# Attention scores computed twice from stacked halves of Q and K, decays of the scan held in PSUM, and all scan inputs made on GpSimd

### What does this kernel compute?

```python
# B, S, D = 4, 256, 256; 16 heads of 16; state of 16; d_inner 256
x = x + attn0(layernorm(x))        # ternary weights, 8-bit rows, causal softmax
x = x + xattn0(ctx, layernorm(x))  # selective scan over 256 steps
x = x + ffn0(layernorm(x)); x = x + attn1(...); x = x + cross1(...); x = x + moe1(...)

# attn0, per sequence and head
attn = einsum('bhsd,bhtd->bhst', q, k) / sqrt(16)
attn = softmax(where(causal, attn, -1e30)); out = einsum('bhst,bhtd->bhsd', attn, v)

# xattn0, for each of the 256 steps, for 4 x 256 channels and 16 states
dA = exp(dt[..., None] * A)
state = state * dA + (dt * u)[..., None] * b[:, None, :]
y = einsum('bdn,bn->bd', state, c)
```

### What was edited?

- The decays of one scan step are written by ACT into two PSUM banks (one buffer, 1024 columns, the first column of each sequence left at zero), and the scan reads them there. Before, they lay in SBUF in two buffers of 1028 columns. `decay(m)` may now start only when scan m-1 has ended.
- Both halves of every state's scan input are made by POOL, two steps ahead, from a row of B that a DMA broadcasts to 128 partitions. DVE makes none, and PE and ACT no longer make B rows.
- Q and K are split into a high part (float32r, on ACT) and the rest (on POOL), stored to DRAM, and loaded again by 12 DMAs for two pairs of heads as stacks of 128 rows, four stacks in a ring. One pass over such a stack holds all products of the parts. `key_rows` and the parity masks are gone.
- Scores are computed twice: once as [query, key] for the row maxima alone, five pairs of heads ahead (`LEAD`), and once as [key, query], with the maxima subtracted by small products, so that ACT's exponentials need no transpose and no copy. The maxima of four pairs are turned into rows in three dependent steps between PE and ACT (`max_rows`, `max_parts`), in PSUM bank 0, which the second half of a pair's scores also uses.
- DVE's order is scan, two row maxima of one pair, read-out. Five pairs' maxima stand ahead of the first scan.

```diff
+        decays = ctx.enter_context(nc.psum_tensor("decays", [P, 1024], F32))
+        bank += [decays[:, 0:512], decays[:, 512:1024]]
...
-        DBP = q_words[:, 0:2 * KD * SEG].rearrange("p (g l) -> p g l", l=SEG)
-        BROW = q_words[:, 2 * KD * SEG:2 * KD * SEG + 512]
+        BROW = q_words.rearrange("p (a n) -> p a n", a=2)
...
+        QHI = XN[:].rearrange("p t e -> p (t e)").bitcast(F32R).rearrange("p (k n) -> p k n", k=KD)
+        KHI = PRT[:].bitcast(F32R).rearrange("p (k n) -> p k n", k=KD)
+        QLO, KLO = QK[:, 0].bitcast(F32R), QK[:, 1].bitcast(F32R)
...
+        DBU = scan_mem[:, 0:2 * KD * 2 * S].rearrange("p (a n) -> p a n", a=2)
+        scratch = DA[:].rearrange("p a g l -> p (a g l)")
+        ST = scratch[:, 0:KD * 2 * S].rearrange("p (g l) -> p g l", l=S)
+        QSR = [w[:].rearrange("p (a u j q) -> p a u j q", a=2, u=2, j=2)[:, a] for w in (
+            QST0, over("QST1", "QK", [P, 2 * GP * S], F32R)) for a in range(2)]
+        KSR = [w[:].rearrange("p (a u n) -> p a u n", a=2, u=2)[:, a] for w in (
+            over("KST0", "sqj", [P, GP * S], F32R), over("KST1", "DA", [P, GP * S], F32R, KD * 2 * S)) for a in range(2)]
...
+            def split_out(c, n, tile, part):
+                sp.dma_start(parts[n].rearrange("(k p) w t -> w p k t", k=KD)[part, :, :, c * 512:c * 512 + 512],
+                             tile[:, :, c * 512:c * 512 + 512]).then_inc(ev("parts%d" % c), 16)
+            def b_row(i):
+                if i >= 2:
+                    sp.wait_ge(ev("dbu"), 2 * (i - 1))
+                sp.dma_start(BROW[:, i % 2, :], rows_b[i:i + 1, :].broadcast_to([P, TOK])
+                             ).then_inc(ev("brow%d" % (i % 2)), 16)
+            def stacks(v):
+                if v >= 4:
+                    sp.wait_ge(ev("st_mm"), 4 * (v - 3))
+                b, us = v // 4, slice(2 * (v % 4), 2 * (v % 4) + 2)
+                q, k = (parts[n].rearrange("(u j d) w t -> j (d w) u t", j=2, d=HD)[:, :, us, b * S:(b + 1) * S]
+                        for n in range(2))
+                for j in range(2):
+                    for rep in range(2):
+                        row = 64 * j + 32 * rep
+                        sp.dma_start(QSR[v % 4][row:row + 32, :, j, :].bitcast(F32), q[j]
+                                     ).then_inc(ev("stack%d" % (v % 2)), 16)
+                        for w in range(2):
+                            sp.dma_start(KSR[v % 4][row + w:row + 32:2, :, :].bitcast(F32), k[j, rep::2]
+                                         ).then_inc(ev("stack%d" % (v % 2)), 16)
+            b_row(0)
+            b_row(1)
+            for c in range(2):
+                sp.wait_ge(ev("hi"), 4 * c + 2)
+                split_out(c, 0, QHI.bitcast(F32), 0)
+                sp.wait_ge(ev("lo"), 4 * c + 2)
+                split_out(c, 0, QT, 1)
+                sp.wait_ge(ev("hi"), 4 * c + 4)
+                split_out(c, 1, KHI.bitcast(F32), 0)
+                sp.wait_ge(ev("lo"), 4 * c + 4)
+                split_out(c, 1, KT, 1)
+                sp.wait_ge(ev("parts%d" % c), 16 * 4)
+                sp.wait_ge(ev("zero"), c + 1)
+                if c == 1:
+                    sp.wait_ge(ev("dt_sum"), KD)
+                stacks(2 * c)
+                stacks(2 * c + 1)
+            for s in range(0, 2 * NS, 2):
+                if s // 2 + 2 < NS:
+                    b_row(s // 2 + 2)
+                if s // 2 + 4 < NPAIR // 2:
+                    stacks(s // 2 + 4)
...
+            def low_parts(c, hi, raw, dst, n):
                 cs = slice(c * 512, c * 512 + 512)
                 for k in range(KD):
-                    pool.wait_ge(ev("q_raw"), 2 * c + k + 1)
-                    own(pool.tensor_scalar(QTO[:, k, cs], QT[:, k, cs], own_[:, 7:8], 1.0, ALU.mult, ALU.mult))
-                    pool.tensor_scalar(QT[:, k, cs], QT[:, k, cs], own_[:, 6:7], 1.0, ALU.mult, ALU.mult
-                                       ).then_inc(ev("q_out0"), 1)
-                pool.wait_ge(ev("sbc"), c + 1)
-                for k in range(KD):
-                    pool.wait_ge(ev("k_raw"), 2 * c + k + 1)
-                    pool.tensor_tensor(KT[:, k, cs], KT[:, k, cs], SBC[:, cs], ALU.mult).then_inc(ev("k_out"), 1)
-            def scan_inputs(i):
-                pool.wait_ge(ev("brow"), i + 1)
-                pool.wait_ge(ev("scan"), CREDIT + 2 * i)
+                    pool.wait_ge(ev("hi"), 4 * c + n + k + 1)
+                    pool.tensor_tensor(dst[:, k, cs], raw[:, k, cs], hi[:, k, cs].bitcast(F32), ALU.subtract
+                                       ).then_inc(ev("lo"), 1)
+            for c in range(2):
+                low_parts(c, QHI, QT, QLO, 0)
+                low_parts(c, KHI, KT, KLO, 2)
+            def scan_inputs(m):
+                i, half = m // 2, m % 2
+                if half == 0:
+                    pool.wait_ge(ev("brow%d" % (i % 2)), 16 * (i // 2 + 1))
+                if m >= 2:
+                    pool.wait_ge(ev("scan"), CREDIT + m - 1)
+                cs = slice(half * 512, half * 512 + 512)
                 pool.tensor_tensor(
-                    DBP[:, :, 1:].rearrange("p (k b) l -> p k b l", k=KD),
-                    DTU[:, :, 512:].rearrange("p k (b l) -> p k b l", b=2),
-                    BROW.rearrange("p (b l) -> p b l", b=2).unsqueeze(1).broadcast_to([P, KD, 2, S]), ALU.mult
-                ).then_inc(ev("dbu_p"), 1)
+                    DBU[:, half].rearrange("p (k n) -> p k n", k=KD), DTU[:, :, cs],
+                    BROW[:, i % 2, cs].unsqueeze(1).broadcast_to([P, KD, 512]), ALU.mult
+                ).then_inc(ev("dbu"), 1)
...
-            def key_rows(n):
-                b, hp = n // (H // 2), n % (H // 2)
-                if n >= KEYS:
-                    pool.wait_ge(ev("s_mm0"), CREDIT + 2 * (n - KEYS) + 2)
-                pool.tensor_scalar(KM[:, hp % KEYS, :], KT[:, hp // KEYS, b * S:(b + 1) * S],
-                                   own_[:, 8 + hp % KEYS:9 + hp % KEYS], 1.0, ALU.mult, ALU.mult
-                                   ).then_inc(ev("k_out"), 1)
...
+            for m in range(2 * NS):
+                sum_states(m)
+                if m + 2 < 2 * NS:
+                    scan_inputs(m + 2)
...
+            def high_parts(c):
+                cs = slice(c * 512, c * 512 + 512)
+                for n, dst, raw in ((0, QHI, QT), (2, KHI, KT)):
+                    for k in range(KD):
+                        act.wait_ge(ev("qk_raw"), 4 * c + n + k + 1)
+                        act.activation(dst[:, k, cs], raw[:, k, cs], ACT.Copy).then_inc(ev("hi"), 1)
+            act.wait_ge(ev("rows_b"), 32)
+            high_parts(0)
+            high_parts(1)
...
             def decay(m):
-                half = m % 2
-                act.wait_ge(ev("scan"), CREDIT + m - 1)
-                act.wait_ge(ev("dt_ready"), 3)
+                half, i = m % 2, m // 2
+                act.wait_ge(ev("scan"), CREDIT + m)
                 for k in range(KD):
-                    ins = act.activation(DA[:, half, 2 * k:2 * k + 2, 1:],
-                                         DT[:, k, half * 512:half * 512 + 512].rearrange("p (b l) -> p b l", b=2),
-                                         ACT.Exp, scale=A2[:, k, m // 2:m // 2 + 1])
+                    ins = act.activation(DAP[:, 2 * k:2 * k + 2, 1:],
+                                         DT[:, k, half * 512:half * 512 + 512].rearrange("p (b l) -> p b l", b=2)[:, :, 1:],
+                                         ACT.Exp, scale=A2[:, k, i:i + 1])
                 ins.then_inc(ev("da"), 1)
...
+            def max_parts(g, j):
+                if j == 0:
+                    act.wait_ge(ev("mx"), GP * (g + 1))
+                    act.activation(MXR[:, :, :, 0:2 * GP], MX[:].unsqueeze(2).broadcast_to([P, 2, 3, 2 * GP]), ACT.Copy
+                                   ).then_inc(ev("mr"), 1)
+                act.wait_ge(ev("t_mm"), 3 * g + j + 1)
+                act.activation(MR[0:96, g % 2, :], bank[0][0:96, 0:2 * P], ACT.Copy).then_inc(ev("mr"), 1)
+            def exponentials(s):
+                act.wait_ge(ev("st_mm"), 2 * s + 1)
+                if s >= 2:
+                    act.wait_ge(ev("o_mm"), s - 1)
+                act.activation(PX[:, s % 2, 0:2 * S], bank[KT0_BANK][:], ACT.Exp).then_inc(ev("exp0"), 1)
+                act.wait_ge(ev("st_mm"), 2 * s + 2)
+                act.activation(PX[:, s % 2, 2 * S:3 * S], bank[KT1_BANK][:, 0:2 * P], ACT.Exp).then_inc(ev("exp0"), 1)
             for i in range(4):
                 values_out(i)
+            act.wait_ge(ev("dt_sum"), KD)
+            act.wait_ge(ev("a_neg"), 1)
+            decay(0)
+            for j in range(3):
+                max_parts(0, j)
+            act.wait_ge(ev("parts1"), 16 * 4)
+            for s in range(NPAIR):
+                turnover = s % GP == GP - 1 and s // GP + 1 < NGRP
+                if turnover:
+                    max_parts(s // GP + 1, 0)
+                exponentials(s)
```

(223 more changed lines are left out.)

211 lines of the change are left out of this document (62 added, 149 removed).

### Where does the old version spend its time?

One profiled execution on the slowest core, in us unless ns is written; L12 is line 12 of the kernel. 1 busy time (PEld: TensorE's weight loads), 2 busy tenths in 40 slices (PEclk: granted clock), 3 DMA queues, 4 the chain that ended last, 5 costly groups with the idle time before them and its releaser, 6 DMA issues.

```text
span 487.7 us, 6271 instructions; the slowest of 8 cores (481.2 to 487.7 us)
## 1 busy us (share of the span) xinstructions
PE 388.3 (80%) x2107; PEld 292.7 (60%) x2107; DVE 384.3 (79%) x626; ACT 261.5 (54%) x577; POOL 222.4 (46%) x157
## 2 busy tenths in 40 slices
PE   5998577778987777677777619688868999899997
PEld 2443366666876666565666405457645978786675
DVE  2789779999999999999999997889997232553422
ACT  2749576554666555656555113879943532572321
POOL 8256987767766666776675570005810000000000
PEclk9889969777777878889988567889999878899999
DMA  8600000000000000000002200220077824000000
GB/s 231 220 1 1 0 0 1 1 0 1 1 2 0 0 2 0 1 0 2 0 1 64 111 0 0 88 87 0 0 233 210 270 66 172 1 1 1 0 1 11
DMA packets 4178, 21.75 MB, mean 45 GB/s; under 512 B 681, under 2 KB 1714, under 8 KB 2866
## 3 DMA queue, kind: packets, MB, share of 16 engines
q1 hardware_dynamic: 4146, 21.35, 13.6%
HBM read 21.22 MB, written 0.13 MB: 44 GB/s over the span
## 4 chain that ended last, share of the span: by engine, by line
DVE 50%; PE 31%; issue 7%; ACT 5%; POOL 4%; DMA 2%; SPq 0%; DVEq 0%; ACTq 0%; POOLq 0%
PE bank L1220 27%; DVE scan_mem L947 25%; DVE PROD L956 7%; DVE mx L929 4%; DVE XN L840 2%; DMA CTXP<-ctxT_dram 2%; POOL QK L387 1%; POOL QTO L380 1%; DVE stats L814 1%; ACT UD L673 1%; DVE rm L1062 1%; ACT PROD L642 1%; POOL QK L381 1%; PE bank L1564 1%; DVE XN L1037 1%
## 5 line engine op out<-in xcount | busy, mean ns | idle before, releaser
L404 POOL TENSOR_TENSOR Y<-Y,PROD 128x1024 f32<-128x1024 f32 x32 | 75.5, 2360 | 30.5 <-DVE PROD L956 30.5
L553 ACT ACTIVATE PR<-bank,mx 128x256 f32<-128x256 f32 (+1 forms) x128 | 46.9, 420 | 60.3 <-DVE mx L929 60.3
L947 DVE TENSOR_TENSOR_SCAN scan_mem<-DA,QTC 128x1028 f32<-128x1028 f32 x16 | 68.4, 4276 | 0.1
L1220 PE MATMUL bank<-BC,SEL 128*128 128x512 bf16 x64 | 28.6, 449 | 40.9 <-DVE PROD L956 37.6
L1220 PEld LDWEIGHTS bank<-ATTN,PT 128*128 128x128 f32 x384 | 55.4, 216 | 7.5 <-issue 7.2
L947 DVE TENSOR_TENSOR_SCAN scan_mem<-DA,scan_mem 128x1028 f32<-128x1028 f32 x16 | 59.5, 3719 | 0.0
L1220 PE MATMUL bank<-ATTN,PT 128*128 128x17 f32 x384 | 54.0, 268 | 6.2 <-DVE XN L966 6.2
L393 POOL TENSOR_TENSOR QTC<-DTU,QTC 128x1024 f32<-128x1024 f32 x16 | 37.8, 2363 | 34.6 <-DVE scan_mem L947 34.5
L1220 PE MATMUL bank<-sqj,QK 128*128 128x256 f32 (+1 forms) x128 | 40.0, 401 | 7.6 <-ACT PR L553 7.4
L562 ACT ACTIVATE PT<-bank 128x256 f32<-128x256 f32 x64 | 31.4, 491 | 27.1 <-PE bank L1355 26.8
L572 ACT ACTIVATE DA<-UD,A 128x512 f32<-128x512 f32 x64 | 42.8, 726 | 4.4 <-POOL DTU L423 4.4
(11 more groups left out here) (304 smaller groups left out, 858.3 us busy)
## 6 DMA issues: line engine op xcount, KB each, us to landing
WEA<-we_dram SPq DMA_DIRECT2D x4, 768.0 KB, 9.4
QK<-wkv_dram SPq DMA_DIRECT2D x1, 2048.0 KB, 7.6
WQ<-wq_dram SPq DMA_DIRECT2D x1, 2048.0 KB, 8.2
UD<-wo_dram SPq DMA_DIRECT2D x1, 2048.0 KB, 8.4
X<-x_dram SPq DMA_DIRECT2D x1, 1024.0 KB, 7.2
QK<-w_dram SPq DMA_DIRECT2D x1, 1024.0 KB, 11.0
CF<-cf_dram SPq DMA_DIRECT2D x1, 1024.0 KB, 12.0
CP<-cp_dram SPq DMA_DIRECT2D x1, 1024.0 KB, 15.0
```

Source lines behind the costliest of these rows:

```text
L404: pool.tensor_tensor(ys, ys, PROD[:, m % 2].rearrange("p (k b) l -> p k (b l)", k=KD), ALU.add).then_inc(ev("y_acc"), 1)
L553: ins = act.activation(PR[:, u % 2, j, 0:nk * P], sbank[:, j * S:j * S + nk * P], ACT.Exp, bias=mx[:, u % 4, j:j + 1])
L947: dve.tensor_tensor_scan(ST.rearrange("p g l -> p (g l)"), DA[:, m % 2].rearrange("p g l -> p (g l)"), (DBU, DBP)[m % 2].rearrange("p g l ...
L1220: return pe.matmul(o, l, r, start=start, stop=stop)
```

### What were the times without the change?

| | us |
|---|---|
| time, median of 3 (lowest, highest) | 488.13 (486.76, 496.15) |
| span of the profiled execution (slowest of 8 cores) | 487.7 |
| spans of the other cores | 481.2 to 484.8 |
| PE busy in it | 388.3 (80%) |
| DVE busy | 384.3 (79%) |
| ACT busy | 261.5 (54%) |
| POOL busy | 222.4 (46%) |
| granted PE clock, mean of this core | 0.858 of full speed |

### What did the forecast say?

DVE was taken as the bound, POOL just below. Steps of 176 us, 5 for writing out attention, 12 for changes of group and 6 for PE gave a 199 us loop; 488 - 15 + 10 = 483, taken as 482 us, range 466 to 501.

### What happened to the run time?

The kernel now needs 12.9% more time.

The changed kernel took 549.19 us (median of 5, 549.01 to 552.24) against 488.13 us (median of 5, 486.76 to 496.15) for the kernel before: a ratio of 1.129, with a 95% interval of 1.124 to 1.134. It is slower by 61 us. Measured again on another chip, where the kernel before took 502.50 us, it was 1.125 of it. In the profiled executions of the changed kernel and its variants the part behind the last scan took 211 to 214 us on some cores and 223 to 230 us on others, at a granted clock of 0.75 to 0.81 in much of it where the first had 0.93 to 1.00, so the experiments' times are compared only with the kernel before on the same chip, and their loops by the starts of the scans.

A forecast was written before the change was run, and what follows sets the result against it.

The forecast's parts named there:

- 15 us less for the loop: Loop of 32 scan steps: it becomes about 199 us, 15 less, with DVE's scan inputs gone and scans shorter.
- 10 us more for the start: Ahead of the first scan: storing parts and loading stacks and B rows loses 10 us.
- the 6 us for PE's chain: Loop: PE's chain, near 3 us, must fit beneath a scan; at a low granted clock it won't, 6 us added.
- the first scan near 73 us: Start: 4 MB out and 3 MB back from 42 us, up to 29 us; first scan near 73 instead of 63.3 us.
- a scan of 3.2 us: DVE in each step: with its decays in PSUM the scan loses its excess over 4.28 us and takes 3.2 us.
- a step of 5.5 us: DVE in each step: 3.2 + 1.21 + 0.66 + 0.41 = 5.5 us, 176 us for 32 steps.
- 1.7 us each, 12 in all: Seven changes of group: second score product waits for ACT's last maxima copy, behind a decay waiting for the scan; 12 us.
- The strongest rival: Loop: small stack DMAs and PE's lower clock hold every step to 6.3 us, 503 us; slower in all had chance 0.25.

### Why was the prediction wrong?

The prediction was 482 us, 6 us faster; measured were 549 us, 61 us slower. It was right that DVE would lose its scan inputs and the scans their excess, and that the start would lose time. By stages it had 15 us less for the loop and 10 us more for the start; measured from first to last scan the loop took 37 us more, the start 26 us more, and the rest 3.5 us less.

**Main cause: PE and DVE took turns in every step, with PE at half clock.** In the changed kernel the C row (the product that spreads C for DVE's read-out) stands at the head of PE's step and waits for the read-out of the step before; the maxima that DVE must do before its read-out need the scores at the tail of the same PE step. So a step is the sum of 5.7 us of PE and 2.2 us of DVE, 7.9 us, and not the greater of them. DVE waited 98.8 us for PE in the maxima alone. Times are given here as shares of the kernel before on the same chip, and the changed kernel took 1.125 to 1.129 of it. With only the C row moved behind the scores that fell to 0.992. With the order left alone and four unused products put in PE's gap of 1.7 us, the granted clock rose from 0.50-0.52 to 0.94-1.00 and the kernel fell to 0.991. With both, it took 0.962 of the kernel before. From first to last scan the loop was 207.0 us before and 244.3 us in the changed kernel; with the C row moved it was 179.6 us, with the clock raised 171.8, with both 158.2. So raising the clock alone removes the loss in the loop, and at the upper level the order costs another 13.6 us (171.8 against 158.2). What the order costs at the lower level alone isn't separated, as moving the C row raised the clock too, to 0.72.

**The step that failed: the 6 us for PE's chain.** The forecast said that PE's chain of C row, transposed scores, values and scores, near 3 us, must fit beneath a scan, that at a low granted clock it wouldn't, and added 6 us. The chain was the right one, and 3 us is what it takes at the upper level of 2.4 GHz (3.1 us with the unused products in the gap). But the forecast gave the shortfall 6 us for the whole loop where it recurs in every step. At 1.2 GHz the chain is 5.7 us, the scan above it 2.3 us, and the difference of 3.4 us is paid in nearly every step, and more at the changes of group: 98.8 us of waiting in all. DVE was relieved of about 74 us, 19 of scan inputs (16 of 1.2 us) and 55 of scans (73 us for all 32 instead of 128). And a shorter scan gives PE less cover and not more: beneath 2.3 us the chain doesn't fit even at the upper level.

**The clock itself had no forecast, only the condition "at a low granted clock".** The kernel before also had gaps on PE, and ran at 0.78 to 0.83; the changed kernel, with PE busy for a little more of the time, ran at 0.50 to 0.52 on its slowest core. The Trainium skill, page "TensorE: Matmul & The Clock Gate", section "What's actually happening", says that the throttled state is the default and activity releases it. The run with unused products agrees: it made the same chain of real work quicker by adding work. Why a busier PE was granted less than before, no run here settles. A burst of unused products ahead of the loop alone did nothing: 1.128 against 1.125, with the clock back at 0.59 to 0.61.

**The start was forecast 10 us later, with the first scan near 73 us.** It came at 89.1 us, 26 us later than before. The forecast added up bytes at the rate of one large load, 2 MB in 8.2 us. The time went into the number of DMAs and into waits one behind the other: 24 small ones at 0.61 us each on SP, 14.5 us, stood in front of the stores of the second half of Q and K; those landed 5.5 us after the last issue; POOL zeroed buffers for 2.3 us; and then 12 more DMAs were issued. Splitting the issuing of the first stacks over SP and ACT brought the first scan of that core forward by 7 us, to 82.1 us. The last store went out 9.7 us sooner but took 8.9 us to land instead of 5.5. The Trainium skill, page "DMA: Bandwidth & Descriptors", section "Issuing engines are not separate DMA queues", says that the time to initiate a DMA is usually small relative to the DMA itself. Here it isn't: 0.61 us for each issue of 24, against 2.2 us from issue to landing, and the issues are one behind the other.

**The DVE terms, a scan of 3.2 us and a step of 5.5 us, were too long.** The scan took 2.29 us, less than any scan of the kernel before (2.97 us the least on any core). The bound of DVE is therefore 4.6 us a step (2.29 + 0.69 + 0.42 + 1.21), and POOL's, two operations of 2.36 us, 4.7 us. With PE made early and fast (C row behind the scores, unused products in the gap) the ordinary steps did take that, 4.5 to 4.7 us, and the loop 158 us in all against 207 us before. The term was missed on the good side, and was worth nothing in the changed kernel, since DVE only waited longer.

**The changes of group were forecast at 1.7 us each, 12 in all, for a wait for ACT's last copy of the maxima.** In the changed kernel PE stood idle for that copy for 0.3 us in all. The seven steps with a change still took 17 us more than ordinary ones, as PE's own products for the maxima rows, at half clock, lengthened the ring. With PE early and fast such a step took 6.3 us against 4.7, 1.6 us more, so the size was near right there, but PE's waits for ACT's copies of the maxima add up to only 5.5 of those 11 us.

**The strongest rival, that stack DMAs and PE's clock hold every step to 6.3 us and the kernel to 503 us,** had the right engine and too small a size, 7.9 us a step. The stack loads had no part in it: at steps of 5.1 us the same loads, in the same number, kept up.

Between cores the loop took about 224 or 240 to 247 us; the quicker ones show a clock near 0.6 in it, the others 0.51 to 0.54 in most of it. The ordinary steps are equally long on both, 7.9 us; the quicker cores are quicker only around the changes of group, where they are granted a higher clock for a while. Which cores are quick changes from run to run. Why a core falls into one or the other wasn't tried.

### What carries over to other kernels?

When an edit frees the engine that bounds a loop, write down the ring of waits for one step with durations at both levels of the PE clock, and look for a wait at the head of one in-order engine's step whose signal comes from another engine that needs the tail of the same step: there the times add. Move the instruction with the late wait behind the one that the other engine needs. Count DMAs as well as bytes: here, at 0.6 us per issue, 24 small loads (1 MB) held up the store behind them by 8.5 us.

### What did the runs show of the hardware?

- The scan over 1024 columns with one operand in PSUM took 2.28 to 2.29 us in all 32 steps. With both operands in SBUF, 1028 columns took 2.97 us at the least and 3.7 and 4.3 us on average, by the buffer of the inputs. What of the gain is PSUM and what POOL's changed work beside the scan, no run separates.
- Work that nothing uses made the kernel quicker: with four more products of 512 columns in each step PE's granted clock went from 0.50-0.52 to 0.94-1.00, and the time from 1.125 to 0.991 of the kernel before.
- SP and ACT each needed about 0.6 us to issue one DMA of 32 or 64 KB, also while both issued at once.
